# A GNN and MoE block on one core: second normalise on VectorE, and some residual sums placed earlier

## The chip, the core and the metric

The kernel runs on one core of a Trainium2 chip. The metric is the device time of one execution in microseconds (us), and the time before is the median of three runs. TensorE multiplies (PE in the profile, its weight loads PEld), VectorE is DVE, ScalarE is ACT, GpSimd is POOL, SyncE is SP. Each engine runs its own list of instructions in order; they wait for one another on semaphores, and a semaphore is raised when an instruction has ended.

## The reference, cut to what matters

Input: x of 2048 rows (tokens) by 256, and an adjacency matrix of 2048 by 2048. The first half of the network is a graph attention layer; the second a transformer block with a mixture of experts, and a residual around it. This is what the change touches:

```python
z = _layernorm(x)                    # Z in the kernel, biased with bo
x2 = z + ctx @ wo + bo               # attention output added
h2 = _layernorm(x2, ln2_g, ln2_b)    # rows normalised, then scaled
probs = softmax(h2 @ router_w + router_b); topk_idx = top_k(probs, 2)
for i in range(8):                   # experts, capacity 410 tokens each
    ...
    out = out.at[sel].set(yi, mode='drop')   # last expert of a token wins
return x + x2 + out                  # x: the rows after the first half
```

## The kernel before, in words

The 2048 rows are 16 tiles of 128. Attention is worked off in 16 units (2 groups of 4 heads, each by 8 stretches of 256 queries), each of 32 steps (`STEPS`): a step makes one block of scores on TensorE (L942), ScalarE makes its exponential (L1415), TensorE weighs the values with it (L956) and sums rows (L962). For the next unit TensorE also makes products for the row maxima (L925), which VectorE reduces (L1704). These use two wide PSUM buffers in turn, in an order (`RING`) written out by hand, so each product waits for the reader of the product before the last. GpSimd adds up probabilities (L713, ten instructions of 128x1024 in each unit but the last).

What comes behind the attention is cut into 8 chunks of 2 tiles. Chunks 0 to 5 are hosted in units 9 to 14, chunk 6 in unit 15, at hand-written steps (`HOSTED`, `HOSTED_LAST`); chunk 7 follows at the end. For a chunk: TensorE multiplies by `wo` (L994), VectorE adds it to Z (`sum_x2`, L1739) and takes mean and variance (`norm_stats`, L1475 to L1480, step 28), GpSimd raises the variance to the power -1/2 (L614), VectorE makes `shift` = -mean x rstd (`shift_x2`, L1747, step 30), and ScalarE makes the normalised rows N2 = Z x rstd + shift (`norm_x2`, L1373, step 31, ahead of that step's exponential). In the last unit and behind it the rows are turned on TensorE (L1004), routed (L1014), ranked (L1771 to L1787) and given slots (L1794 to L1806); GpSimd scatters them into `moe_in` (L698).

The sum X + Z of old and new rows (`finish_x12`, L1753) is made on VectorE, for chunks 0 to 4 at steps 0, 1, 3, 5 and 7 of the last unit (`X12_STEPS`), for chunks 5 to 7 behind the split of the first expert's weights (`weight_lo`, L1851) and tokens (`x_lo`, L1858). When all 16 tiles are summed (semaphore `x12_dve`) and the tokens of expert 0 have been loaded (`xe_in[0]`), GpSimd scatters them, with the token number, into `moe_x` (L728). SyncE waits for the same sums ahead of storing them to the output (L564) and of the weights of expert 2; it then waits for the scatter and loads `xslot`, the sums in slot order (L547). Each expert's output rows, turned on TensorE (`turn_y`, L1112), are added to them on VectorE (`keep_y`, L1868) and scattered into the output (L735).

```python
pool.wait_ge(x12_dve, T)
pool.wait_ge(xe_in[0], 32)
```

Of the kernel before, what the change touches and what calls it, by code (L numbers as in the profile page):

```python
# [9 lines left out]
ALU = mybir.AluOpType  # L10
ACT = mybir.ActivationFunctionType
# [26 lines left out]
def gnn_moe_kernel(nc: bass.Bass, x, adj, W_sa, a_sa, W_gcnb, b_gcnb, Wa, ba, Wb, bb,  # L38
                   ln1_g, ln1_b, ln2_g, ln2_b, wq, bq, wk, bk, wv, bv, wo, bo,
                   router_w, router_b, w1, b1, w2, b2, out):  # L40
    with ExitStack() as ctx:
        def sb(name, shape, dt=F32):
            return ctx.enter_context(nc.sbuf_tensor(name, shape, dt))

        def sem(name):
            return ctx.enter_context(nc.semaphore(name))
# [7 lines left out]
        Z = sb("Z", [P, T, D])  # L54
# [36 lines left out]
        N2 = R1[:, 0:T * D].rearrange("p (t d) -> p t d", t=T)  # L91
# [36 lines left out]
        mv = sb("mv", [P, T, 2])  # L128
        veps = sb("veps", [P, 2, T])
        rstd = sb("rstd", [P, 2, T])  # L130
        minus_mean = sb("minus_mean", [P, T])
        shift = sb("shift", [P, 2, T])
# [129 lines left out]
        wo_done = sem("wo_done")  # L262
        x2_made = sem("x2_made")
        normed = sem("normed")
        shift2_made = sem("shift2_made")
        lg_read = sem("lg_read")
        pos_read = sem("pos_read")
        lg_done = sem("lg_done")
# [62 lines left out]
        def pe_tiles(u):  # L331

            return PE_LAST if u == UNITS - 1 else PE_KT
# [13 lines left out]
        CHUNKS = tuple((c, c + 2) for c in range(0, T, 2))  # L347
        ENDS = len(CHUNKS) - 1
# [5 lines left out]
        HOSTED_LAST = dict(zip(STAGES[0:5], (14, 15, 16, 18, 19)))  # L354
        LATER, STRIDE = dict(zip(STAGES[5:], (1, 2, 4, 5, 8, 9))), 4
        POW_SUM = 8
        X12_STEPS = (0, 1, 3, 5, 7)

        def stage_step(c, stage):

            if c == ENDS:
                return STEPS * UNITS + 100 + STAGES.index(stage)
            if stage in LATER:
                return STEPS * (UNITS - 1) + STRIDE * c + LATER[stage]
            return STEPS * (HOST + c) + (HOSTED_LAST if c == ENDS - 1 else HOSTED)[stage]

        def chunks_at(st, stage):

            return [c for c in range(ENDS) if stage_step(c, stage) == st]

        def tiles_of(c):

            return range(*CHUNKS[c])

        def wide_of(c):

            return CHUNKS[c][1] - CHUNKS[c][0]
# [30 lines left out]
        def place_at(st):  # L408

            def step(u):  # L410
                first = STEPS * (u - 1) + RING_STEPS[ITEMS]
                return first + ROW_LAG if u > 0 and first >= 0 else -1

            return [u for u in range(UNITS) if step(u) == st]
# [748 lines left out]
        def _(act):  # L1163
            A = nc.scalar.activation
            with nc.allow_non_contiguous_dma(reason="small vectors"):
                for w, at in ((Wa, 0), (Wb, 1)):
                    wv_ = w.rearrange("o (s k p) -> p (o s) k", s=2, p=P)
                    for s in range(2):
                        for k in range(KT):
                            c = WA + D + 2 * s + at  # L1170
# [111 lines left out]
            for n in range(GROUPS):  # L1282
                c, jt = divmod(n, T)
# [67 lines left out]
            def place_max(u):  # L1351

                g, c = u // NC, u % NC
                act.wait_ge(max_turned, u + 1)
                A(q_stack[HROWS:HROWS + 1, 4 * g:4 * g + 4, c * UQ:(c + 1) * UQ],  # L1355
                  slot_of(MAXIMA, u, ITEMS)[0:1, :].rearrange("o (h n) -> o h n", h=4), ACT.Copy).then_inc(max_placed, 1)
# [9 lines left out]
            for u in place_at(-1):  # L1366
                place_max(u)

            def norm_x2(c):

                act.wait_ge(shift2_made, c + 1)
                for t in tiles_of(c):
                    A(N2[:, t, :], Z[:, t, :], ACT.Identity, bias=shift[:, 0, t:t + 1], scale=rstd[:, 0, t:t + 1]).then_inc(normed, 1)  # L1373

            def keep_h2(c):

                ts = slice(CHUNKS[c][0] * P, CHUNKS[c][1] * P)
                for k in range(KT):
                    act.wait_ge(turned, 16 + KT * c + k + 1)
                    A(xT[:, k, ts], slot_of(TURN, c)[:, k * BANK:k * BANK + 2 * P], ACT.Identity, bias=ln2[:, 1, k:k + 1],  # L1380
                      scale=ln2[:, 0, k:k + 1]).then_inc(turned_kept, 1)

            def weight_hi(e, q):
                part = slice(q * 1024, (q + 1) * 1024)
                if q == 0:
                    act.wait_ge(w_in[e % 2], 32 * (e // 2 + 1))
                    if e >= 2:
                        act.wait_ge(f2_done, KT * (e - 1))
                A(w_split[e % 2][:, 0, part], w_land[e % 2][:, part], ACT.Copy, scale=WSCALE).then_inc(w_hi, 1)

            for m in range(END_STEP + 1):
                u, kt, pair = m // STEPS, m % STEPS // 2, m % 2
                for v in place_at(m):
                    place_max(v)
                for c in chunks_at(m, "norm"):
                    norm_x2(c)
                for c in chunks_at(m, "keep"):
                    keep_h2(c)
                if m >= LAST:
                    continue  # L1400
                act.wait_ge(s_mm, m + 1)
                if m in (6, 10, 14):
                    act.wait_ge(stacked[{6: 3, 10: 2, 14: 4}[m]], 16 * 12)
                if pair == 0 and m >= 2 * PTK:

                    k0 = m // 2 - PTK
                    u0, kt0 = divmod(k0, T)
                    act.wait_ge(pv_done, k0 + 1)
                    if kt0 in pe_tiles(u0):
                        act.wait_ge(ones_done, len(PE_KT) * u0 + pe_tiles(u0).index(kt0) + 1)  # L1410
                    elif u0 < UNITS - 1:
                        act.wait_ge(p_summed, u0 * SUM_OPS + max(SUM_KT.index(kt0), 1))
                    else:
                        act.wait_ge(last_p_summed, max(SUM_LAST.index(kt0), 1))
                A(PT[:, kt % PTK, pair * 2 * UQ:(pair + 1) * 2 * UQ], B[SCORE_BANK[m % 3]], ACT.Exp,  # L1415
                  scale=SCALE).then_inc(p_made, 1)

            for q in range(4):
                weight_hi(0, q)
            norm_x2(ENDS)  # L1420
            keep_h2(ENDS)

# [11 lines left out]
            for e in range(EXPERTS):  # L1435
                for f in range(FT):
                    m = e * FT + f
                    act.wait_ge(f1_done, m + 1)
                    if m >= 2:
                        act.wait_ge(hid_lo, m - 1)  # L1440
                    A(hid32[m % 2], B[2 + m % 2][:, 0:CAP], ACT.Gelu, bias=b1c[:, e, f:f + 1],  # L1441
                      scale=1.0 / WSCALE).then_inc(f1_kept, 1)
# [9 lines left out]
        def _(dve):  # L1452
            v = nc.vector
# [11 lines left out]
            def link(ins):  # L1465
                step(ins)
                settle()
# [15 lines left out]
            def await_rstd():  # L1483
                dve.wait_ge(rstd_made, norms[0])

            def normalise(dst, src, t):
                return v.tensor_scalar(dst[:, t, :], src[:, t, :], mv[:, t, 0:1], rstd[:, 0, t:t + 1], ALU.subtract, ALU.mult)
# [25 lines left out]
            for k in range(KT):  # L1513
# [6 lines left out]
                                   op0=ALU.mult, op1=ALU.subtract).then_inc(wg_lo, 1)  # L1520
            dve.wait_ge(wg_hi, 2)
            v.scalar_tensor_tensor(out=WG16[:, 1], in0=WG[:, :, :], scalar=WSCALE, in1=WG16[:, 0],
                                   op0=ALU.mult, op1=ALU.subtract).then_inc(wg_lo, 1)
# [123 lines left out]
            for n in range(GROUPS):  # L1647
                c, jt = divmod(n, T)
# [93 lines left out]
                norm_stats(Z, *CHUNKS[c], wait=lambda t: dve.wait_ge(x2_made, t + 1))  # L1742

            def shift_x2(c):
                ts = slice(*CHUNKS[c])
                await_rstd()
                v.scalar_tensor_tensor(out=shift[:, 0, ts], in0=mv[:, ts, 0], scalar=-1.0, in1=rstd[:, 0, ts],  # L1747
                                       op0=ALU.mult, op1=ALU.mult).then_inc(shift2_made, 1)

            def finish_x12(c):  # L1750

                for t in tiles_of(c):
                    v.tensor_tensor(X[:, t, :], X[:, t, :], Z[:, t, :], ALU.add).then_inc(x12_dve, 1)  # L1753
# [44 lines left out]
            def give_slots(c):  # L1798
                ts = slice(*CHUNKS[c])
                dve.wait_ge(pos_read, 2 * (c + 1))  # L1800
                link(v.tensor_tensor(val[:, ts, :], val[:, ts, :], kept[:, ts, :], ALU.mult))

                link(v.tensor_reduce(slot[:, ts], val[:, ts, :], AX.X, ALU.max))
                link(v.tensor_scalar(slot_off[:, ts], slot[:, ts], 0.0, float(SKIP), ALU.is_equal, ALU.mult))
                link(v.tensor_tensor(slot_sc[:, ts], slot[:, ts], slot_off[:, ts], ALU.add))
                v.tensor_copy(slot_s[:, ts], slot_sc[:, ts]).then_inc(slots_made, 1)  # L1806
# [4 lines left out]
            for st in range(END_STEP + 1):  # L1811
# [19 lines left out]
                for i in range(1, len(SUM_LAST)):  # L1831
                    if SUM_LAST_STEPS[i - 1] == st - (LAST - STEPS):
                        sum_probs(i)
                for c, first in enumerate(X12_STEPS):
                    if first == st - (LAST - STEPS):
# [7 lines left out]
            rank(ENDS)  # L1843
            read_pos(ENDS)
            give_slots(ENDS)
            dve.wait_ge(scattered[ENDS], 16 * wide_of(ENDS))

            def weight_lo(e, q):
# [5 lines left out]
            def x_lo(e):  # L1854
                for k in range(KT):
                    dve.wait_ge(xe_hi, 2 * e + k + 1)
                    dve.wait_ge(xe_kept, 2 * e + k + 1)
                    v.tensor_tensor(xeT[e % 2][:, 1, k, :], xe32[:, k, :], xeT[e % 2][:, 0, k, :],  # L1858
                                    ALU.subtract).then_inc(xe_lo, 1)
# [11 lines left out]
            for q in range(4):  # L1871
                weight_lo(0, q)
            x_lo(0)
            for c in range(len(X12_STEPS), len(CHUNKS)):
                finish_x12(c)
            for e in range(EXPERTS):
                for f in range(FT):
                    m = e * FT + f
# [22 lines left out]
            for i, r in enumerate(tile_rows):  # L1901
# [4 lines left out]
                                       in1=xslot[e % 2][0:r, i, 0:D], op0=ALU.mult, op1=ALU.add).then_inc(y_kept, 1)  # L1906
# [25 lines left out]
```

## Time and profile before

| | |
|---|---|
| median of 3 runs | 914.78 us (912.69 to 922.82) |
| the profiled execution | 912.97 us, its span 911.0 us |
| TensorE busy | 827.7 us (91%) |
| VectorE busy | 671.7 us (74%) |
| ScalarE busy | 587.6 us (64%) |
| GpSimd busy | 493.6 us (54%) |
| mean granted TensorE clock | 0.962 |

The span runs from the first to the last instruction; the time of the execution has some 2 us around it. Attention units run from 258 to about 713 us, the routing's end to 728, the experts from 735 to the end. A granted clock of 1.00 is TensorE's upper level of 2.4 GHz, 0.50 its lower one of 1.2 GHz; a mean in between is a stretch with both.

### The profile page before, as it was taken

What the parts mean: (1) busy time and instruction counts of PE and PEld (TensorE: products, weight loads), DVE (VectorE), ACT (ScalarE), POOL (GpSimd) and SP (SyncE); (2) the same over time, 40 slices, a digit from 0 to 9 for tenths busy, and PEclk for the clock granted to TensorE, in tenths of its full rate; (3) what the DMA queues carried; (4) which work ended last, traced back from release to release, by engine and by line L of the source; (5) the groups of instructions that cost most, each with busy time, mean ns of one, the idle gap of its engine ahead of it and who ended that gap; (6) DMA issues with size and microseconds to landing.
All of it is one profiled execution on the core that took longest, in us unless ns stands there. A gap on an engine that the chain in (4) does not pass through costs nothing.

```text
span 911.0 us, 18750 instructions
## 1 busy us (share of the span) xinstructions
PE 827.7 (91%) x7412; PEld 477.3 (52%) x7412; DVE 671.7 (74%) x1122; ACT 587.6 (64%) x1055; POOL 493.6 (54%) x305
## 2 busy tenths in 40 slices
PE   4888999999989999999999999999969567999995
PEld 3577888785344444444444444444445334555554
DVE  6766678768668888888888887888887554667662
ACT  2464659667757667777777566666655455788781
POOL 2205010113868999999999779888843335211122
PEclk9999999999989999999999999999979768999998
DMA  6999829200650000000020000000000357544401
GB/s 160 178 199 190 114 51 293 51 1 3 143 136 2 1 2 2 1 2 2 1 94 2 2 1 1 1 1 2 1 11 37 125 179 256 182 144 157 141 29 36
DMA packets 86458, 66.80 MB, mean 73 GB/s; under 512 B 51196, under 2 KB 79063, under 8 KB 86372
## 3 DMA queue, kind: packets, MB, share of 16 engines
q1 hardware_dynamic: 79684, 51.45, 22.0%
q0 software_dynamic: 5248, 14.16, 7.0%
q8 instruction: 59, 0.97, 0.4%
q10 hardware_dynamic: 1440, 0.01, 0.1%
q14 instruction: 27, 0.22, 0.1%
HBM read 44.68 MB, written 16.39 MB: 67 GB/s over the span
## 4 chain that ended last, share of the span: by engine, by line
PE 64%; POOL 9%; DVE 7%; issue 5%; DMA 5%; SPq 4%; ACT 4%; POOLq 0%; ACTq 0%; DVEq 0%
PE B L942 12%; PE B L956 11%; POOL scratch L713 7%; PE wide L821 6%; PE wide L925 6%; PE wide L1140 6%; PE B L1157 6%; PE B L818 4%; SPq L487 4%; PE B L962 3%; DMA R<-R 2%; PE B L875 2%; POOL moe_x L728 1%; DMA R<-in_adj_dram 1%; DVE mx L1704 1%
## 5 line engine op out<-in xcount | busy, mean ns | idle before, releaser
L1415 ACT ACTIVATE R<-B 128x512 f32<-128x512 f32 x512 | 276.4, 599 | 139.6 <-PE B L942 77.2
L1704 DVE TENSOR_REDUCE mx<-wide 128x2 f32<-128x1024 f32 x256 | 303.9, 1221 | 68.6 <-PE wide L925 67.5
L713 POOL TENSOR_TENSOR scratch<-scratch,R 128x1024 f32<-128x1024 f32 x135 | 318.7, 2361 | 19.9 <-ACT R L1415 10.8
L942 PE MATMUL B<-R 97*128 97x256 f16 x1024 | 162.5, 280 | 8.1 <-ACT R L1415 8.0
L956 PE MATMUL B<-R 128*32 128x256 f32 x2048 | 152.3, 397 | 0.0
L942 PEld LDWEIGHTS B<-R 97*128 97x128 f16 x1024 | 78.3, 98 | 116.0 <-ACT R L1415 60.1
L821 PE MATMUL wide<-R,scratch 128*128 128x257 f16 x768 | 127.3, 275 | 0.0
L818 PE MATMUL B<-R 128*128 128x258 f16 x512 | 98.9, 275 | 11.0 <-DVE scratch L1563 6.1
L735 POOL DMA_INDIRECT out_dram<-R x32 | 31.0, 968 | 108.1 <-DVE R L1868 93.5
L821 PEld LDWEIGHTS wide<-R,scratch 128*128 128x128 f16 x768 | 75.4, 98 | 10.0
L1140 PE MATMUL wide<-T,R 128*128 128x410 f16 x384 | 77.9, 353 | 2.3 <-DVE T L1858 2.3
L956 PEld LDWEIGHTS B<-R 128*32 128x32 f32 x2048 | 48.9, 110 | 58.9 <-ACT R L1415 31.2
L1555 DVE SCALAR_TENSOR_TENSOR scratch<-scratch,cap_j,R 128x512 f32<-128x512 f32 x64 | 49.0, 765 | 36.4 <-ACT scratch L1201 30.8
L644 POOL TENSOR_TENSOR rstd<-veps,half 128x8 f32<-128x8 f32 x4 | 7.6, 1898 | 114.1 <-DVE veps L1638 114.1
L1208 ACT ACTIVATE scratch<-scratch 128x512 f16<-128x512 f32 x64 | 40.2, 628 | 44.0 <-PE wide L821 35.5
L1880 DVE TENSOR_TENSOR R<-R 128x410 f16<-128x410 f32 x64 | 37.5, 586 | 40.3 <-ACT R L1444 40.3
L1441 ACT ACTIVATE R<-wide,b1c 128x410 f32<-128x410 f32 x64 | 38.1, 596 | 36.6 <-PE wide L1140 34.4
L818 PEld LDWEIGHTS B<-R 128*128 128x128 f16 x512 | 50.0, 99 | 19.2 <-issue 8.2
L1157 PE MATMUL B<-R 128*128 128x410 f16 x336 | 59.6, 336 | 0.0
L1140 PEld LDWEIGHTS wide<-T,R 128*128 128x128 f16 x384 | 38.9, 101 | 31.4 <-issue 7.6
L925 PE MATMUL wide<-scratch,WG 32*128 32x512 f16 x256 | 46.3, 386 | 3.5 <-ACT R L1355 1.4
L962 PE MATMUL B<-R,onesf 128*32 128x256 f32 x664 | 49.2, 384 | 0.0
(185 smaller groups left out, 1113.0 us busy)
## 6 DMA issues: line engine op xcount, KB each, us to landing
R<-in_L_ffn_w_dram SPq DMA_DIRECT2D x16, 1024.0 KB, 7.3
R<-in_adj_dram POOLq DMA_DIRECT2D x16, 512.0 KB, 10.8
moe_x<-blank SPq DMA_DIRECT2D x1, 3212.5 KB
moe_in<-blank SPq DMA_DIRECT2D x1, 3200.0 KB
R<-moe_x SPq DMA_DIRECT2D x8, 385.5 KB
R<-scratch SPq DMA_DIRECT2D x24, 128.0 KB, 2.3
T<-moe_in SPq DMA_DIRECT2D x8, 384.0 KB
XI<-in_x_dram SPq DMA_DIRECT2D x4, 512.0 KB, 8.2
```

What stands on the lines that cost most here:

```text
L713: nc.gpsimd.tensor_tensor(p_sum[:, u % 2], PT[:, SUM_KT[0] % PTK, :] if i == 1 else p_sum[:, u % 2], PT[:, SUM_KT[i] % PTK, :], ALU.add).t ...
L818: mm(B[4 + i][:, 0:GW], adjT[:, c % 2, jt, i, :], G[:, q, jt, :], start=(jt == 0 and q == 0), stop=(jt == T - 1 and q == 1))
L821: ins = mm(B[i][:, 0:D + 1], E16[:, n % 3, r, rows_i], H[:, q, jt, 0:D + 1], start=(jt == 0 and k == 0), stop=(jt == T - 1 and k == 2))
L925: ins = mm(slot[:, j * BANK:(j + 1) * BANK], high_of(0, g)[hi, qs], high_of(1, g)[hi, ks], start=True, stop=True)
L942: ins = mm(B[SCORE_BANK[m % 3]][:, j * UQ:(j + 1) * UQ], k_stack[0:HROWS + 1, h, kt * P:(kt + 1) * P], q_stack[0:HROWS + 1, h, c * UQ:(c + ...
L956: ins = mm(B[6][h * DK:(h + 1) * DK, 0:UQ], V[:, kt, (4 * g + h) * DK:(4 * g + h + 1) * DK], PT[:, kt % PTK, h * UQ:(h + 1) * UQ], start=F ...
L962: ins = mm(B[6][h * DK:(h + 1) * DK, UQ:2 * UQ], onesf[:, :], src[:, h * UQ:(h + 1) * UQ], start=False, stop=last)
L1140: ins = mm(B[2 + m % 2][:, 0:CAP], w1_of[e % 2][:, a, k, f * P:(f + 1) * P], xeT[e % 2][:, b, k, :], start=(n == 0 and k == 0), stop=(n == ...
L1157: ins = mm(B[4 + d][:, 0:CAP], w2_of[e % 2][:, a, f, d * P:(d + 1) * P], hid[e % 2][:, b, f, :], start=(f == 0 and n == 0), stop=(f == FT ...
L1415: A(PT[:, kt % PTK, pair * 2 * UQ:(pair + 1) * 2 * UQ], B[SCORE_BANK[m % 3]], ACT.Exp, scale=SCALE).then_inc(p_made, 1)
L1555: v.scalar_tensor_tensor(out=W[:, n % 4, :], in0=W[:, n % 4, :], scalar=cap_j[:, jt:jt + 1], in1=adjT[:, c % 2, jt, :, :].rearrange("p i n ...
L1704: v.tensor_reduce(mx[:, :, :].rearrange("p (r j q) a -> p r q a j", r=2, j=2)[:, k // 8, k // 4 % 2, k % 4, :], slot_of(MAXIMA, u, k)[:, : ...
```

## The change

The normalised rows of all eight chunks are made by VectorE, at the step at which it made `shift`, with one instruction a tile, (Z - mean) x rstd, the helper `normalise` that an earlier stage uses. ScalarE's `norm_x2` and its wait are gone, and so are `shift` and its semaphore. The sums X + Z of chunks 5 and 6 are made at steps 14 and 30 of the last unit, those of chunk 7 right behind the slots of the last chunk; VectorE's loop over them behind the first weight split is gone.

```diff
-        X12_STEPS = (0, 1, 3, 5, 7)
+        X12_STEPS = (0, 1, 3, 5, 7, 14, 30)
...
-            def norm_x2(c):
-
-                act.wait_ge(shift2_made, c + 1)
-                for t in tiles_of(c):
-                    A(N2[:, t, :], Z[:, t, :], ACT.Identity, bias=shift[:, 0, t:t + 1], scale=rstd[:, 0, t:t + 1]).then_inc(normed, 1)
...
-                for c in chunks_at(m, "norm"):
-                    norm_x2(c)
...
-            norm_x2(ENDS)
             keep_h2(ENDS)
...
             def shift_x2(c):
-                ts = slice(*CHUNKS[c])
                 await_rstd()
-                v.scalar_tensor_tensor(out=shift[:, 0, ts], in0=mv[:, ts, 0], scalar=-1.0, in1=rstd[:, 0, ts],
-                                       op0=ALU.mult, op1=ALU.mult).then_inc(shift2_made, 1)
+                for t in tiles_of(c):
+                    normalise(N2, Z, t).then_inc(normed, 1)
...
             give_slots(ENDS)
+            finish_x12(ENDS)
             dve.wait_ge(scattered[ENDS], 16 * wide_of(ENDS))
...
             x_lo(0)
-            for c in range(len(X12_STEPS), len(CHUNKS)):
-                finish_x12(c)
```

The helper:

```python
def normalise(dst, src, t):
    return v.tensor_scalar(dst[:, t, :], src[:, t, :], mv[:, t, 0:1], rstd[:, 0, t:t + 1], ALU.subtract, ALU.mult)
```

## Rows read from the trace of the kernel before

**Rows 1.** The page, part 4: shares of the chain that ended last

```profile
PE 64%; POOL 9%; DVE 7%; issue 5%; DMA 5%; SPq 4%; ACT 4%; POOLq 0%; ACTq 0%; DVEq 0%
```

**Rows 2.** Stretches by unit: start:end, us, busy PE, PEld, DVE, ACT, POOL, PEclk, DMA

```profile
464.40:489.94 25.54, 25.54 (x283) 11.19 (x282) 21.26 (x20) 18.17 (x33) 23.58 (x11) 1.00 0.22 82
...
518.44:548.61 30.17, 28.97 (x289) 12.99 (x289) 24.86 (x28) 19.36 (x37) 24.21 (x12) 0.94 0.00 1
548.61:578.81 30.20, 29.02 (x289) 13.07 (x289) 24.84 (x28) 19.34 (x36) 24.18 (x12) 0.94 0.01 2
578.81:607.45 28.64, 27.45 (x289) 12.63 (x289) 24.85 (x28) 19.36 (x36) 24.22 (x12) 1.00 0.01 1
607.45:636.08 28.63, 27.45 (x289) 12.63 (x289) 24.84 (x28) 19.35 (x36) 24.21 (x12) 1.00 0.01 2
```

**Rows 3.** Timeline, border of units 12 and 13: start, duration, line, [idle before]

```profile
603.57 2.35 POOL L713 TENSOR_TENSOR scratch<-scratch,R 128x1024 f32<-128x1024 f32 x1
603.98 1.97 DVE L1747 SCALAR_TENSOR_TENSOR shift<-mv,rstd 128x2 f32<-128x2 f32 x1
605.86 1.21 DVE L1704 TENSOR_REDUCE mx<-wide 128x2 f32<-128x1024 f32 x1
605.97 1.09 ACT L1373 ACTIVATE R<-Z,shift,rstd 128x256 f32<-128x256 f32 x2 [1.22 <-DVE shift L1747]
606.00 2.35 POOL L713 TENSOR_TENSOR scratch<-scratch,R 128x1024 f32<-128x1024 f32 x1
607.60 0.39 PE L942 MATMUL B<-R 97*128 97x256 f16 x2 [1.19 <-ACT R L1415]
607.93 0.39 PE L925 MATMUL wide<-scratch 32*128 32x512 f16 x2
```

**Rows 4.** Timeline: the same normalise at L1691 beside GpSimd's work

```profile
216.73 0.41 DVE L1691 TENSOR_SCALAR R<-XI,mv,rstd 128x256 f32<-128x256 f32 x1 [0.18 <-POOL rstd L644]
216.93 1.22 POOL L675 TENSOR_TENSOR R<-scratch 128x512 f16<-128x512 f32 x1
217.06 2.41 DVE L1691 TENSOR_SCALAR R<-XI,mv,rstd 128x256 f32<-128x256 f32 x2
218.12 1.20 POOL L675 TENSOR_TENSOR R<-scratch,WG 128x512 f16<-128x512 f32 x1
```

**Rows 5.** Timeline: a sum of old and new rows, start of unit 15

```profile
663.47 2.58 DVE L1753 TENSOR_TENSOR XI<-XI,Z 128x256 f32<-128x256 f32 x1
```

**Rows 6.** Stretches (columns as rows 2): expert 0 to 1, 1 to 2

```profile
752.27:779.27 27.00, 21.72 (x114) 12.08 (x113) 12.85 (x20) 15.15 (x25) 14.56 (x13) 0.87 0.71 247
779.27:798.12 18.85, 18.85 (x113) 11.06 (x113) 12.92 (x20) 14.94 (x25) 3.86 (x4) 1.00 0.50 164
```

**Rows 7.** Timeline of the expert stage's start; last line: landing of L728's DMAs

```profile
735.50 0.45 PE L1102 MATMUL wide<-identf,T 128*128 128x128 f32 x1 [9.24 <-DMA T<-moe_in]
742.65 0.97 POOL L728 DMA_INDIRECT moe_x<-XI,slot_s  x1 [11.97 <-DVE XI L1753]
764.15 0.97 POOL L728 DMA_INDIRECT moe_x<-XI,slot_s  x1 [0.31 <-issue]
770.14 0.42 DVE L1868 TENSOR_TENSOR R<-B,R 128x256 f32<-128x256 f32 x1 [5.37 <-DMA R<-moe_x]
770.71 0.45 PE L1112 MATMUL B<-identf,scratch 128*128 128x128 f32 x1 [5.28 <-DVE R L1868]
...
DMA to landing us min/median/max: 2.3/6.0/8.5
```

**Rows 8.** Timeline: the last divide, the last chunk's normalise and slots

```profile
713.37 0.96 DVE L1718 RECIPROCAL scratch<-B 128x128 f32<-128x128 f32 x1 [0.19 <-PE B L962]
719.04 0.16 DVE L1747 SCALAR_TENSOR_TENSOR shift<-mv,rstd 128x2 f32<-128x2 f32 x1 [0.84 <-POOL rstd L614]
719.24 0.60 ACT L1373 ACTIVATE R<-Z,shift,rstd 128x256 f32<-128x256 f32 x1 [3.83 <-DVE shift L1747]
727.40 0.17 DVE L1806 CAST slot_s<-slot_sc 128x2 uint32<-128x2 f32 x1
```

More of the change, by code:

```diff
@@ L264, in gnn_moe_kernel @@
         normed = sem("normed")
-        shift2_made = sem("shift2_made")
         lg_read = sem("lg_read")
```

## The prediction

> **What bounds the kernel now.** I read the page first: TensorE is busy 91% of the span and holds 64% of the chain of waits, the other engines are woven in [rows 1]. Then the stretches by unit, since the change touches seven of them and what follows. A plain unit of the attention stage takes 25.54 us with TensorE busy throughout. A unit that hosts a chunk takes 28.6 to 30.2 us [rows 2]. Three of the hosting units are at a mean granted clock of 1.00 and 28.6 us (two shown; 636.08 to 664.72 is the third), the two of 30.2 us are at 0.94: the clock was at its lower level for a part of them. In the hosting units the wait that ends last at the border of two units is the normalising [rows 3]: GpSimd starts a probability sum at 603.57; VectorE starts `shift` at 603.98, 2 elements wide, and holds it 1.97 us, until that sum is over (603.57 + 2.35 = 605.92); ScalarE waits for it, normalises two tiles (605.97 + 1.09), and only then makes the exponential that TensorE needs, so TensorE stands 1.19 us and issues its next maxima product at 607.93. Last I read the start of the expert stage: expert 0 to 1 takes 27.00 us where 1 to 2 takes 18.85 [rows 6], and TensorE stands 5.28 us for the first output rows of expert 0, which wait for old rows from `moe_x` [rows 7].
>
> **Normalising on VectorE, chunks 0 to 4.** ScalarE loses two activations a chunk and the wait ahead of them; VectorE loses the `shift` and gets two `tensor_scalar` of 128x256. What do these cost beside GpSimd's sums? The same instruction stands elsewhere, at L1691 [rows 4]: the first takes 0.41 us; the second and third, with a GpSimd sum under way, end at 219.47, 0.15 us behind GpSimd's sum that began at 218.12 (218.12 + 1.20 = 219.32). So each is held until the running GpSimd instruction is over, and between two of them GpSimd got its next one in. VectorE's sums of 128x256 in the same place behave likewise, 2.58 us for one [rows 5].
> Worked on the border in [rows 3]: the first normalise starts at 603.98, as `shift` does, and ends at 605.92 + 0.15 = 606.07. GpSimd's next sum starts at 606.00 and runs 2.35 us; the second normalise waits for it and ends at 608.50. VectorE's next instruction starts 0.08 us before the end of the one ahead (217.14 against 217.06), so the maxima reduce starts at 608.42 in place of 605.86 and ends at 608.42 + 1.21 = 609.63. Queued behind it are the other reduces. TensorE waits for just this one: the maxima product of step 2 goes into the bank that this reduce frees. It is issued at 609.7 and not at 607.93: **+1.8 us** a border, all of it on the path, since TensorE has no other gap in the unit that could take it up. ScalarE's freedom (its exponential could run 2 us sooner) is hidden behind that wait. Five borders (chunks 0 to 4): **+8.8 us**.
>
> **TensorE's clock.** Today TensorE stops at 607.60 - 1.19 = 606.41 [rows 3]. With ScalarE free, the two matmuls of the next score follow at once, to about 606.6, and it stands until 609.7: 3.1 us in place of 1.2. Today two of the five units lose 1.56 us to the lower clock (30.20 - 28.64) behind a stop of 1.2 us. With a stop more than twice as long I take it that all five do: 3 x 1.56 = **+4.7 us**. Bounds: nothing more; and the cost behind the 5.28 us stop of the expert stage, 27.00 - 18.85 - 5.28 = 2.87 us each, which is 5 x 2.87 - 2 x 1.56 = +11.2. I take the nearer row, the same place in the same loop.
>
> **Chunks 5 and 6, the last unit, chunk 7.** At the border of chunk 5 no maxima product follows. VectorE sets the pace there with the sums of old and new values, held by GpSimd in the same way [rows 5]; a normalise more takes one of the slots and ScalarE's wait goes. I take 0, between -1.2 (the wait of [rows 3] gone) and +2.4 (one more slot behind GpSimd). Chunk 6 is normalised when GpSimd has no sums left: two at a spacing of 0.33 us [rows 4] in place of a `shift`, on a VectorE that is without a gap there: +0.6. Two sums of chunk 5 at step 14 lie beside TensorE's work and cost nothing; if that cover were gone, 2 x 0.33 us. Two sums of chunk 6 at step 30 stand ahead of the last divide, which waited only 0.19 us [rows 8]: 0.67 - 0.19 = +0.5. Chunk 7: ScalarE starts at 719.24 and takes 1.09 us for two, as in [rows 3], to 720.33; VectorE would start where `shift` does, at 719.04, and take 0.33 + 0.41, to 719.78 [rows 4, 8]: -0.6. Together **+0.5 us**.
>
> **Sums of tiles 10 to 15 sooner.** GpSimd's rows into `moe_x` wait for all sums and then for the load of expert 0. Today the sums are last, and it starts at 742.65. The last slots are done at 727.57 [rows 8]; with two sums right behind them the condition is met at about 728.3, and it starts when the load has landed, which is when TensorE gets its tokens: 735.50 [rows 7]. That is 7.1 us sooner. The last of 16 went at 764.15, the first output rows were added at 770.14; 7.1 us less is 763.0. TensorE stopped at 770.71 - 5.28 = 765.4. So the stop goes, with 2.4 us to spare, and with it the low clock behind it: 27.00 - 18.85 = **-8.1 us**. SyncE's queue moves with it: the four stores of the output and the weights of expert 2 stand behind the same wait and go some 3 us sooner, nothing waits for them. Behind the stage TensorE is without a gap and gains nothing more.
>
> **Sum.** 8.8 + 4.7 + 0.5 - 8.1 = +5.9 us. The profiled execution took 912.97 us (span 911.0); that gives **918.9 us**. It lies 1.8 us below the median shown (914.78) and within the three runs.
>
> **Rivals.**
> *VectorE gets in between.* By the durations above, the second normalise would start at 606.07 - 0.08 = 605.99 and GpSimd's next sum at 606.00: a tie. In [rows 4] GpSimd's second started 0.1 us ahead, so the rows don't decide it. If VectorE wins, both are done at 606.4, the reduce ends at 607.55 and the product goes at 607.6, 0.3 sooner than today: 5 x -0.3 = -1.6; the two clock drops may go (0 to -3.1, I take half). Sum: -1.6 - 1.5 + 0.5 - 8.1 = -10.7, 902.3 us. The Trainium skill (SBUF — State Buffer, Who interferes with whom) says that whichever of the two issues first has the shared ports for its whole instruction and the other blocks fully; by that rule, read with those 10 ns, it would be this case. [rows 4] agree with the blocking. Chance 0.27.
> *The clock falls for longer.* A stop of 3.1 us in each of five units costs what the stop of 5.28 us costs: 8.8 + 11.2 + 0.5 - 8.1 = +12.4, 925.4 us. It ends slower; it passes +9.1 once a border costs 2.2 us of clock. For it: the stop is nearer in length to a whole one; against: TensorE is busy at once behind it. Chance 0.15.
> *The rows land late.* Landing of these DMAs took 2.3 us for the quickest, 8.5 for the slowest [rows 7]; now the last is issued while weights and stores still move. With 6.2 us more the first add is at 769.2 and 3.8 us of the stop stay; with the clock I leave a gain of 3: 8.8 + 4.7 + 0.5 - 3 = +11.0, 924 us. Chance 0.07.
> *Neither normalise is held.* The reduce ends at 605.9, the product goes at 606.6: -1.3 a border: -6.7 - 3.1 + 0.5 - 8.1 = -17.4, 895.6 us. [rows 4] speak against it. Chance 0.05.
>
> **Chances and range.** The forecast has 0.46; its own range is 914 (no more clock drops) to 922. About 1%, 9.1 us, is what a measurement of this kernel can tell from no change. Faster by more: the fourth rival and most of the first, 0.25. Slower by more: most of the second and third and the edge of the forecast, 0.22. Within: 0.53. The range goes from the first rival (901.5) to the second (925.5); it leaves out the fourth and the ends of both, under 0.2.
>
> **What would show it.** Right: in the hosting units the second normalise takes about 2.5 us, the first reduce behind it starts at a GpSimd sum's end, TensorE waits for it some 3 us, and these units take 30.4 us at a clock of 1.00 or 32 at 0.94; expert 0 to 1 takes 18.9 us; `moe_x` rows start with TensorE's first expert transposes. Wrong: a second normalise of 0.4 us; a unit of under 28.6 us; a stop of TensorE near the third output transpose of expert 0.

## The result, and the profile after

The changed kernel took 929.2 us (median of 4 runs, 926.48 to 939.21), the kernel before 918.56 us in the runs beside it (912.69 to 922.82). The two medians stand at 1.012 to one another; the ratio of the fast runs alone is 1.0177 with a 95% interval of 1.0119 to 1.0235. So the changed kernel is slower by 1.2 to 2.4%. The forecast was 918.9 us, the range 901.5 to 925.5; the time lies above it.

The page of the changed kernel, parts 1 and 4 (busy time by engine; shares of the chain that ended last). GpSimd, at 9% of the chain before [rows 1], is down to 1%, and VectorE has 11% in place of 7%:

```profile
span 927.0 us, 18742 instructions
...
PE 835.8 (90%) x7412; PEld 479.1 (52%) x7412; DVE 684.3 (74%) x1130; ACT 580.1 (63%) x1039; POOL 493.4 (53%) x305
...
PE 69%; DVE 11%; SPq 7%; DMA 5%; ACT 3%; issue 2%; POOL 1%; ACTq 1%; POOLq 0%; DVEq 0%
```

Stretches of the changed kernel, columns as in [rows 2], cut at the exponential of step 8 of each unit: a plain unit, the five stretches that hold the borders of chunks 0 to 4, the last unit up to the last divide, and the stretch from expert 1's first product to expert 2's, in which the first output rows are added. Behind it the stretch of the kernel before that answers to the last unit:

```profile
473.90:499.44 25.54, 25.54 (x283) 11.19 (x282) 21.26 (x20) 18.18 (x33) 23.59 (x11) 1.00 0.01 3
499.44:532.41 32.97, 29.92 (x291) 13.28 (x290) 27.31 (x29) 18.39 (x34) 24.99 (x12) 0.90 0.00 1
532.41:565.87 33.46, 30.39 (x291) 13.32 (x290) 27.43 (x30) 18.39 (x34) 24.81 (x12) 0.90 0.00 1
565.87:597.79 31.92, 28.86 (x291) 13.02 (x290) 27.20 (x29) 18.39 (x33) 23.49 (x12) 0.95 0.01 2
597.79:631.02 33.23, 30.17 (x291) 13.33 (x290) 27.32 (x29) 18.39 (x34) 24.68 (x12) 0.90 0.01 1
631.02:662.94 31.92, 28.86 (x291) 13.01 (x290) 27.32 (x29) 18.39 (x33) 23.79 (x12) 0.95 0.01 2
662.94:738.04 75.10, 65.63 (x646) 36.24 (x645) 58.42 (x203) 40.37 (x74) 34.81 (x22) 0.86 0.07 25
784.73:803.59 18.86, 18.86 (x113) 11.08 (x113) 12.99 (x21) 14.97 (x24) 3.83 (x4) 1.00 0.63 204
```

```profile
641.61:713.37 71.76, 63.33 (x645) 35.23 (x644) 56.58 (x197) 41.67 (x77) 35.10 (x23) 0.90 0.07 24
```

The five borders add up to 163.5 us; before they were 30.17 + 30.20 + 3 x 28.63 = 146.3 [rows 2]. That is +17.2 us. The last unit adds 3.3, the end of chunk 7 takes 0.5 off, and the expert stretch, 803.59 - 784.73, has the time of an undisturbed expert, where the kernel before had a stop of TensorE and took 27.00 us [rows 6]: -8.1. Sum: +11.9 us. The spans differ by 16.0. The other 4.1 us stand ahead of unit 8 and so ahead of everything that was changed. A part of them is a wait in the graph stage, of VectorE for a DMA that turns adjacency rows: 2.5 us longer in the changed kernel's profile than in the one before, and 8.5 us longer in that of e1 below, which is 12.5 us late at unit 8. Where the remainder arises was not traced. These are the rows of that wait (who waited for whom: us, times, longest), in order for the kernel before, the changed kernel, and e1:

```profile
DVE scratch L1555 <- DMA R<-R: 5.5, 1, 5.5
```

```profile
DVE scratch L1545 <- DMA R<-R: 8.0, 1, 8.0
```

```profile
DVE scratch L1545 <- DMA R<-R: 14.0, 1, 14.0
```

The same exponential of unit 8 starts at 469.8 us in the kernel before, 473.9 in the changed one, and between 466.1 and 482.3 in the seven experiments, none of which changes anything ahead of it. So times of single runs say little here, and the stretches behind that point carry the argument.

The border of [rows 3] in the changed kernel, from the timeline:

```profile
617.02 2.36 POOL L712 TENSOR_TENSOR scratch<-scratch,R 128x1024 f32<-128x1024 f32 x1
617.42 2.11 DVE L1477 TENSOR_SCALAR R<-Z,mv,rstd 128x256 f32<-128x256 f32 x1
619.45 2.50 DVE L1477 TENSOR_SCALAR R<-Z,mv,rstd 128x256 f32<-128x256 f32 x1
619.46 2.34 POOL L712 TENSOR_TENSOR scratch<-scratch,R 128x1024 f32<-128x1024 f32 x1
...
621.87 2.34 DVE L1694 TENSOR_REDUCE mx<-wide 128x2 f32<-128x1024 f32 x2
...
619.25 0.83 PE L941 MATMUL B<-R 97*128 97x256 f16 x6
623.14 0.61 PE L924 MATMUL wide<-scratch 32*128 32x512 f16 x2 [3.06 <-DVE mx L1694]
```

Read it from the top: GpSimd has its sum under way, the first normalise is held for 2.11 us until that is over, the second for 2.50 us by the next sum. Only then the reduce starts, and TensorE, which had its scores out at 620.08, stands 3.06 us for it (1.19 before). ScalarE is not in the picture any more.

### The profile page after: what moved, and what is told of

It reads as the page before. It is cut to its first block, busy times and chain, and to the rows that moved or that the text cites. A ratio compares the mean times of both kernels' runs of the same rounds, so it can differ in the third digit from the quotient of the medians.

```text
span 927.0 us, 18742 instructions
## 1 busy us (share of the span) xinstructions
PE 835.8 (90%) x7412; PEld 479.1 (52%) x7412; DVE 684.3 (74%) x1130; ACT 580.1 (63%) x1039; POOL 493.4 (53%) x305
## 4 chain that ended last, share of the span: by engine, by line
PE 69%; DVE 11%; SPq 7%; DMA 5%; ACT 3%; issue 2%; POOL 1%; ACTq 1%; POOLq 0%; DVEq 0%
PE B L941 13%; PE B L955 13%; PE wide L1139 8%; PE wide L924 7%; PE wide L820 6%; PE B L1156 6%; PE B L817 4%; SPq L486 4%; PE B L961 3%; DVE R L1477 3%; SPq L524 3%; DMA R<-R 2%; DVE mx L1694 2%; PE wide L993 1%; DMA R<-in_adj_dram 1%
## 5 line engine op out<-in xcount | busy, mean ns | idle before, releaser
L941 PE MATMUL B<-R 97*128 97x256 f16 x1024 | 164.8, 283 | 0.7 <-ACT R L1406 0.4
L955 PE MATMUL B<-R 128*32 128x256 f32 x2048 | 156.4, 406 | 0.0
L1139 PE MATMUL wide<-T,R 128*128 128x410 f16 x384 | 75.6, 345 | 2.3 <-DVE T L1848 2.3
L924 PE MATMUL wide<-scratch 32*128 32x512 f16 x256 | 47.5, 399 | 15.3 <-DVE mx L1694 15.3
## 6 DMA issues: line engine op xcount, KB each, us to landing
R<-in_adj_dram POOLq DMA_DIRECT2D x16, 512.0 KB, 11.2
```

Of the source, the lines that this page charges most:

```text
L924: ins = mm(slot[:, j * BANK:(j + 1) * BANK], high_of(0, g)[hi, qs], high_of(1, g)[hi, ks], start=True, stop=True)
L941: ins = mm(B[SCORE_BANK[m % 3]][:, j * UQ:(j + 1) * UQ], k_stack[0:HROWS + 1, h, kt * P:(kt + 1) * P], q_stack[0:HROWS + 1, h, c * UQ:(c + ...
L955: ins = mm(B[6][h * DK:(h + 1) * DK, 0:UQ], V[:, kt, (4 * g + h) * DK:(4 * g + h + 1) * DK], PT[:, kt % PTK, h * UQ:(h + 1) * UQ], start=F ...
L1139: ins = mm(B[2 + m % 2][:, 0:CAP], w1_of[e % 2][:, a, k, f * P:(f + 1) * P], xeT[e % 2][:, b, k, :], start=(n == 0 and k == 0), stop=(n == ...
```

## The experiments

**e1: normalising alone.** Only VectorE's normalising is changed; the sums are where they were.

```diff
-        X12_STEPS = (0, 1, 3, 5, 7, 14, 30)
+        X12_STEPS = (0, 1, 3, 5, 7)
...
-            finish_x12(ENDS)
...
             x_lo(0)
+            for c in range(len(X12_STEPS), len(CHUNKS)):
+                finish_x12(c)
```

> Rows normalised by VectorE as in the changed kernel, the sums of tiles 10 to 15 where they were before. Theory (the held normalises cost, the sooner sums gain): units 10 to 14 keep the changed kernel's 31.9 to 33.5 us, expert 0 to 1 is back at 27 us in place of 18.9, so the kernel is some 8 us slower than the changed one and 20 us (2.2%) or more slower than before. Rival (the sums in the last unit are what costs, by delaying VectorE there): it is faster than the changed kernel and within 1% of before.

Measured: 933.67 us, ratio to before 1.0182 (1.0116 to 1.0249). Its profiled run is one with a slow graph stage, so the stretches decide: borders of 31.9 to 34.1 us, and an expert 0 to 1 that stands again.

```profile
605.99:640.10 34.11, 31.06 (x291) 13.43 (x290) 28.18 (x30) 18.39 (x33) 25.37 (x13) 0.87 0.01 1
640.10:674.14 34.04, 30.98 (x291) 13.63 (x290) 26.46 (x28) 18.40 (x34) 23.18 (x11) 0.87 0.01 1
674.14:746.35 72.21, 63.32 (x645) 34.98 (x644) 57.23 (x199) 40.04 (x73) 34.06 (x22) 0.88 0.07 25
793.22:818.08 24.86, 20.72 (x114) 11.73 (x113) 12.88 (x21) 14.97 (x24) 7.28 (x7) 0.93 0.51 170
```

The loss belongs to the normalising: the sums are absent from the last unit here, and the borders are as long. The last unit is 2.9 us shorter than with the change, which could be put down to the sums; but e3 below has them too and takes 71.88 us there. Two numbers were not hit. The kernel was expected 20 us behind the one before and is 1.8% or 17 us behind, and its stop in the expert stage cost 6.0 us (24.86 - 18.86), not 8.1. About half of that difference is the stop itself, 24.86 - 20.72 = 4.1 us in place of 5.3, the other half a shorter lower clock behind it (0.93 on the mean where [rows 6] has 0.87).

**e2: the sums alone.** ScalarE normalises as before; the sums of tiles 10 to 15 are placed as in the change (the same lines as in e1, the other way round, on the kernel before).

> Rows normalised by ScalarE as before, the sums of tiles 10 to 15 sooner. Theory: units 10 to 14 stay at 28.6 to 30.2 us, the last unit grows by at most 0.5 us, expert 0 to 1 takes 18.9 us: 7.6 us faster than before, ratio 0.992. Rival (sums in the last unit cost): the last unit grows by 3 us as it did with the whole change, and 5 us are gained.

Measured: 911.2 us, ratio 0.9941 (0.9906 to 0.9975).

```profile
491.61:521.77 30.16, 28.97 (x291) 13.00 (x290) 24.85 (x28) 19.35 (x35) 24.88 (x12) 0.94 0.00 1
637.88:709.99 72.11, 63.67 (x646) 35.54 (x645) 57.71 (x201) 42.00 (x78) 35.38 (x23) 0.91 0.07 26
757.08:775.94 18.86, 18.86 (x113) 11.08 (x112) 12.99 (x21) 14.96 (x24) 3.83 (x4) 1.00 0.61 204
```

The hosting units are untouched, the last unit grows by 72.11 - 71.76 = 0.35 us, and the expert stage gives 27.00 - 18.86 = 8.1 us back. This half of the change is a gain by itself, of 0.3 to 0.9% by the interval.

**e3: GpSimd waits for the normalised tiles.** The changed kernel with one wait more; it takes away what holds VectorE.

```diff
                     if i == POW_SUM and u >= HOST:
                         inv_std(*CHUNKS[u - HOST])
+                        pool.wait_ge(normed, CHUNKS[u - HOST][1])
```

> The changed kernel, and GpSimd waits for the two normalised tiles of a chunk before it takes up its probability sums again. Theory (each normalise is held by a running sum of GpSimd): each normalise takes 0.41 us in place of 2.1 and 2.4, TensorE's stop of 3 us at the border falls under 0.5 us, no low clock in units 10 to 14, and these take 27.3 us: 5 x (32.7 - 27.3) = 27 us less than the changed kernel, 15 to 18 us less than before; GpSimd's 1.1 us wait lies in its idle time. Rival (the normalises are slow for another reason, as their pointer operands or the memory they write): they keep 2 us each and the time stays; second rival (GpSimd sets the pace once VectorE is free): they take 0.41 us but the units stay at 28.6 us.

Measured: 894.94 us, ratio 0.9778 (0.9698 to 0.9858). It beats both kernels. One of the five stretches (all are 27.27 or 27.28 us), the last unit, and the border in the timeline:

```profile
573.81:601.09 27.28, 27.28 (x291) 12.72 (x290) 23.65 (x29) 18.40 (x34) 24.27 (x12) 1.00 0.01 2
...
628.36:700.24 71.88, 62.71 (x646) 34.80 (x645) 55.89 (x203) 40.37 (x74) 40.20 (x24) 0.91 0.08 26
```

```profile
593.45 0.73 DVE L1478 TENSOR_SCALAR R<-Z,mv,rstd 128x256 f32<-128x256 f32 x2
594.17 1.23 DVE L1695 TENSOR_REDUCE mx<-wide 128x2 f32<-128x1024 f32 x1
...
594.25 2.36 POOL L713 TENSOR_TENSOR scratch<-scratch,R 128x1024 f32<-128x1024 f32 x1 [1.18 <-ACT R L1407]
...
595.28 0.83 PE L942 MATMUL B<-R 97*128 97x256 f16 x6
596.04 0.39 PE L925 MATMUL wide<-scratch 32*128 32x512 f16 x2
```

Both tiles take 0.73 us together, the reduce follows, TensorE's product comes right behind the scores: TensorE is busy for the whole unit, 27.27 of 27.27 us. The borders come to 136.4 us, 27.1 less than with the change. GpSimd's wait (1.18 us; the profile puts it down to an exponential, but that one was long done, and the wait added here is the one that ended then) lies in time that it had to spare. So the instruction was never slow; it was held.

**e4: TensorE's stop filled.** The changed kernel, in which TensorE works on zeros where it would stand.

```diff
                     scores(u, n)
+                    if n == 2 and HOST < u < UNITS - 1:
+                        pe.wait_ge(p_made, st - 1)
+                        for _ in range(12):
+                            mm(B[SCORE_BANK[(st + 1) % 3]], zero16[:, 0:P], zero16[:, 0:2 * UQ], start=True, stop=True)
```

> The changed kernel, and TensorE makes 12 matmuls of 128x512 zeros into a bank that the next score overwrites, in units 10 to 14 behind the score of step 2, where it would stop. They take 12 x 0.22 = 2.6 us of a stop of 3.0 us. Theory (the stop of TensorE itself costs 1.8 us a border, and the low clock behind it 1.5 to 2.8): the granted clock stays at 1.00 in units 10 to 14 and each takes 30.4 us in place of 31.9 to 33.5, some 11 us less in all; the normalises still take 4.5 us a pair. Rival (the clock is not what the units lose, the late reduces are all of it): no change, or the matmuls come on top.

Measured: 914.38 us, ratio 1.0003 (0.9955 to 1.005). One of the five stretches (all are 30.40 or 30.41 us) and the filled stop:

```profile
584.32:614.72 30.40, 30.10 (x303) 13.79 (x302) 27.23 (x29) 18.39 (x33) 24.24 (x12) 1.00 0.00 1
...
606.86 2.76 PE L1083 MATMUL B<-blank 128*128 128x512 f16 x12 [0.25 <-ACT R L1410]
609.67 0.39 PE L924 MATMUL wide<-scratch 32*128 32x512 f16 x2
```

This splits the loss at the borders into its two terms. With the same held normalises but no standing TensorE the borders are 5 x 30.40 = 152.0 us at a clock of 1.00. The zeros did not put the product off: the reduce that it waits for starts at 608.40 and takes 1.2 us, so it ends at 609.6, as they do. So of 163.5 us the lower clock costs 11.5, and the late reduce costs 152.0 - 5 x 28.63 = 8.9. The kernel before had 3.1 us of clock in its borders (two of 1.56); the change added 8.4.

**e5: GpSimd waits for the first tile only.** As e3, with `CHUNKS[u - HOST][0] + 1` in the wait.

```profile
598.12 0.40 DVE L1478 TENSOR_SCALAR R<-Z,mv,rstd 128x256 f32<-128x256 f32 x1
598.44 0.41 DVE L1478 TENSOR_SCALAR R<-Z,mv,rstd 128x256 f32<-128x256 f32 x1
...
598.61 2.46 POOL L713 TENSOR_TENSOR scratch<-scratch,R 128x1024 f32<-128x1024 f32 x1 [0.86 <-DVE R L1478]
```

With a start 0.17 us ahead VectorE keeps its way, in every border, and GpSimd's sum is 0.1 us longer, less than the 0.2 to 0.3 expected. That is the outcome of Theory A, but it does not decide between the two: the head start came out at 0.17 us and not at 0.08, and by Theory B's own figures VectorE would ask 0.26 us behind its start and GpSimd 0.17 + 0.12 = 0.29, so VectorE is first there too. Theory A alone does not fit the ties, in which VectorE started first and GpSimd had its way (see below). What decides a near tie stays open.

**e6: ScalarE normalises, GpSimd waits for `shift`.** The kernel of e2 with the wait, this time on what VectorE makes there.

```diff
                         inv_std(*CHUNKS[u - HOST])
+                        pool.wait_ge(shift2_made, u - HOST + 1)
```

> ScalarE normalises, as before; the sums of tiles 10 to 15 sooner; and GpSimd waits for VectorE's shift before its next probability sum. Theory (what the units lose, before as after the change, is VectorE held by GpSimd, and not who normalises): shift takes 0.16 us, ScalarE normalises from about 0.4 us behind it, its exponential is in time for TensorE, and units 10 to 14 take 27.3 to 27.6 us at a clock of 1.00; the time equals that of the kernel in which VectorE normalises and GpSimd waits, 0.978 of before, within 0.5%. Rival (ScalarE's 1.1 us ahead of its exponential still stops TensorE): 28.2 us or more a unit, 5 us slower than that kernel.

Measured: 898.44 us, ratio 0.983 (0.9777 to 0.9884). From the exponential of step 8 to that of the next unit it is 27.30 us in all five borders. A stretch of that length, and the border:

```profile
579.30:606.60 27.30, 27.30 (x293) 12.64 (x294) 23.10 (x28) 19.37 (x36) 24.28 (x12) 1.00 0.01 2
```

```profile
598.48 0.15 DVE L1748 SCALAR_TENSOR_TENSOR shift<-mv,rstd 128x2 f32<-128x2 f32 x1
...
599.15 1.08 ACT L1374 ACTIVATE R<-Z,shift,rstd 128x256 f32<-128x256 f32 x2
600.14 1.20 ACT L1416 ACTIVATE R<-B 128x512 f32<-128x512 f32 x2
```

27.30 us, 0.03 from e3. At the borders it is worth nothing who normalises, once VectorE isn't held. In the kernel before it was `shift`, 2 elements wide, held 1.97 us [rows 3], that kept ScalarE and through it TensorE. The ratios of e3 and e6 overlap, and no choice between these two can be made from them.

**e7: GpSimd's sums in halves.** The changed kernel; the first two sums behind the power, in units that host a chunk, are two instructions of 128x512 each. No wait is added.

```diff
-                    nc.gpsimd.tensor_tensor(p_sum[:, u % 2], PT[:, SUM_KT[0] % PTK, :] if i == 1 else p_sum[:, u % 2],
-                                            PT[:, SUM_KT[i] % PTK, :], ALU.add).then_inc(p_summed, 1)
+                    for h in range(2 if i in (POW_SUM, POW_SUM + 1) and u >= HOST else 1):
+                        split = i in (POW_SUM, POW_SUM + 1) and u >= HOST
+                        at = slice(h * 2 * UQ, (h + 1) * 2 * UQ) if split else slice(0, 4 * UQ)
+                        ins = nc.gpsimd.tensor_tensor(p_sum[:, u % 2, at], (PT[:, SUM_KT[0] % PTK] if i == 1 else p_sum[:, u % 2])[:, at],
+                                                      PT[:, SUM_KT[i] % PTK, at], ALU.add)
+                    ins.then_inc(p_summed, 1)
```

> The changed kernel; in the units that host a chunk GpSimd makes the first two of its sums behind the power in two halves of 128x512. No wait is added. Theory (a normalise is held for as long as the running GpSimd instruction still takes): the first normalise takes about 1.0 us, the second 1.2 us, 2.1 us for both in place of 4.5; the stop of TensorE falls to under 1 us and units 10 to 14 take 27.9 to 28.5 us at a clock of 1.00. Rival (the hold is a fixed delay or one for each semaphore step of GpSimd): still 4.5 us for both and 32 us a unit.

One run, 902.0 us (before 914.41). The pair of normalises, and TensorE's stop:

```profile
599.85 2.30 DVE L1481 TENSOR_SCALAR R<-Z,mv,rstd 128x256 f32<-128x256 f32 x2
...
603.34 0.39 PE L928 MATMUL wide<-scratch 32*128 32x512 f16 x2 [0.83 <-DVE mx L1698]
```

```profile
552.00:580.17 28.17, 27.34 (x292) 12.73 (x290) 25.00 (x29) 18.39 (x33) 24.58 (x14) 1.00 0.01 1
```

Half as long a sum, half as long a hold: 2.30 us for both in place of 4.5, a stop of 0.83 us, and 28.17 us a border, from exponential to exponential, at a clock of 1.00 (the stretch shown is one period long). The hold is what is left of the GpSimd instruction that is running.

## Why the prediction was wrong

The order of causes was the forecast's; the time missed the range through two terms that were too small and a base that moves.

- *The held normalises*: right. Predicted to end at 2.09 and 4.52 us behind the start of the first; measured 2.11 and 4.53. The product was put 1.8 us later a border, 8.8 us in five; e4 gives 8.9.
- *TensorE's clock*: this step failed, by its size. I took 3 x 1.56 = +4.7 us, "the nearer row", and e4 shows +8.4. A stop of 3.06 us does not cost what a stop of 1.19 us costs. Against e4's 30.40 us the five borders lost 2.6, 3.1, 1.5, 2.8 and 1.5 us to the lower clock, and those of e1, with the same instructions, 2.8, 1.5, 2.7, 3.7 and 3.6. The bound that I had worked out, 2.87 us for each, was nearer to most of them. The rival built on it (925.4 us) came closer than the forecast: it had the mechanism, at full size in every border, where it came at full size in three of five. Part of its closeness is luck: its +11.2 us of clock stands against 8.4 measured, and the last unit's extra, next below, was not in it. Why one border loses 1.5 and the next 3.1 us was not settled: TensorE stands 3.05 to 3.07 us in each of the ten, and only the clock differs.
- *The last unit*: +1.1 us was put down up to the last divide (0 for the border of chunk 5, 0.6 for chunk 6, 0.5 for the sums at step 30), it was +3.3. The 0 covers two moves that the forecast did not see. These are the parts up to and behind the exponential of step 8 of the last unit, two rows for the kernel before and two for the changed one:

```profile
641.61:674.07 32.46, 30.34 (x294) 15.72 (x292) 28.78 (x48) 21.06 (x40) 22.25 (x11) 0.89 0.00 1
674.07:713.37 39.30, 33.00 (x353) 19.51 (x353) 27.81 (x149) 20.60 (x38) 12.86 (x12) 0.91 0.12 43
...
662.94:690.66 27.72, 27.01 (x291) 13.86 (x289) 24.36 (x28) 19.97 (x38) 21.06 (x10) 1.00 0.00 1
690.66:738.04 47.38, 38.63 (x355) 22.38 (x356) 34.06 (x176) 20.40 (x38) 13.75 (x12) 0.78 0.10 38
```

  At the border of chunk 5 TensorE's stop for ScalarE (1.75 us in the kernel before) and the lower clock behind it are gone: 4.7 us less, outside the -1.2 to +2.4 that were given. VectorE's work has not become less, and behind step 8 TensorE stands longer for it and runs at a lower clock: 8.1 us more. e3 makes both moves (27.72 and 44.16 us) and takes 71.88 us in all, 0.1 over the kernel before, at a clock of 0.91 where the changed kernel has 0.86. The others that normalise on VectorE fall in line: 72.21, 72.67 and 72.44 us at 0.88, 0.91 and 0.91 (e1, e4, e5), 74.76 us at 0.86 (e7). So the instructions cost less than forecast, and the rest goes with the lower clock. In the changed kernel it fell once more behind the stop at chunk 6, of 1.73 us where the kernel before has 1.16, which is the 0.6 forecast for that chunk (the first row is TensorE's stop, the second the stretch behind it). e1, e3, e4 and e5 have the same stop of 1.74 us there and no lower clock behind it, so what decides it stays open:

```profile
722.09 1.09 PE L1003 MATMUL wide<-identf,R 128*128 128x128 f32 x4 [1.73 <-DVE scratch L1750]
...
722.10:725.50 3.40, 3.40 (x26) 1.55 (x30) 2.30 (x19) 1.06 (x3) 1.65 (x2) 0.55 0.19 77
```

- *Chunk 7*: right, -0.6 forecast, -0.5 found (21.61 us from the last divide to the first expert transpose, 22.13 before).
- *The sooner sums*: right, -8.1 forecast and -8.1 in the changed kernel and in e2. GpSimd's rows into `moe_x` start 0.7 us behind TensorE's first expert transpose. The first output rows of expert 0 are added at 788.76, between two other instructions, without a wait on a DMA, so the rival *The rows land late* did not come:

```profile
759.65 1.11 PE L1101 MATMUL wide<-identf,T 128*128 128x128 f32 x4 [9.27 <-DMA T<-moe_in]
760.35 1.26 POOL L727 DMA_INDIRECT moe_x<-XI,slot_s  x1 [5.54 <-DMA T<-moe_in]
...
788.76 0.42 DVE L1858 TENSOR_TENSOR R<-B,R 128x256 f32<-128x256 f32 x1
```

- *The base*: +11.9 us on the profiled execution of before would have been 924.9 us, just inside the range. The profiled execution of before (912.97 us) is among the quickest of its kernel, whose median was 918.56 beside the changed one. The range was built as if the part ahead of the change stood still; its last wait on a DMA alone was 3.7 to 14.0 us where a profile showed it. (The sums of the two rivals at its ends are 902.3 and 925.4 us, where the range has 901.5 and 925.5; that changes nothing.)
- *VectorE gets in between*, chance 0.27: refuted. The tie was real. In each of the 18 borders of the changed kernel, e1 and e4 (six in each, chunk 5's with them) the second normalise started 3 to 9 ns ahead of GpSimd's sum, and each time it was held for the whole of it. With both normalises held, *Neither normalise is held* is refuted as well.

## What to carry to other kernels

Before work is moved from one engine to another, look at what runs beside it on the engine that can hold it: here the price of a 0.4 us VectorE instruction was the rest of GpSimd's running one, and a second in a row paid for a whole one more. A wait that keeps GpSimd back for 1.2 us at each border was worth 27 us here; it is the cheaper order where GpSimd has slack and VectorE has none. And a stop of TensorE is priced with the clock behind it: the 3 us stops lost between 1.5 and 3.7 us again, and matmuls of zeros in their place lost nothing.

## What the runs showed of the hardware that I had not expected

- With VectorE's start 3 to 9 ns ahead of GpSimd's, GpSimd went first in all 18 cases; with 0.17 us ahead (e5) VectorE did. The Trainium skill (SBUF — State Buffer, Who interferes with whom) says that whichever of the two issues first has the shared pair and the other blocks fully. The blocking is what every border shows, 2.50 us for a 0.41 us instruction; with VectorE 0.17 us ahead the order holds, but recorded starts a few ns apart do not tell it: read with them, the rule gives the ties to VectorE, and the traces give them to GpSimd.
- The hold does not depend on the width of the held instruction: `shift`, of 2 elements, was held 1.97 us where the first normalise, of 256, was held to 2.11.
- The same instructions in the same place lost anything from 1.5 to 3.7 us to the lower clock of 1.2 GHz. With TensorE kept at work on zeros (e4) the granted clock was 1.00 in all five stretches.
- The graph stage at the start moved the whole kernel by up to 16 us between profiles (466.1 to 482.3 us at the same exponential); the waits for a transposing DMA, 3.7 to 14.0 us where they occur, are a part of it.
